# Latent attention: the first two score tiles of a round issued among the value tiles before it, eight exponential buffers; and an earlier place for the first batch's key parts

## The chip, the cores and the metric

The kernel runs on one core of a Trainium2 chip. The metric is the device time of one execution in microseconds (us), the median of the runs shown. One more execution was recorded by the hardware profiler; all rows below are from it.

## The reference, cut to what matters

The kernel is a four-layer decoder block: each layer has a gated cross attention and a feed-forward part. The change touches the attention of layers 1 and 2 ("latent attention") and, in layer 1 alone, the stage that makes its queries. For each of 16 batches there are 56 rows times 16 heads = 896 queries and 1500 context keys of width 64 (`kv_r` is the context with rotary positions applied):

```
q_r = jnp.einsum('bshq,hqr->bhsr', q_big, W_qr)
k_r = jnp.einsum('bld,hdr->bhlr', kv_r, W_kr)
scores = jnp.einsum('bhsr,bhlr->bhsl', q_r, k_r)
attn = jax.nn.softmax(scores, axis=-1)
ctx_c = jnp.einsum('bhsl,bld->bhsd', attn, kv_r)
```

The kernel folds the weights of keys and outputs into the queries and the output, so that scores are taken against `kv_r` itself and the softmax result times `kv_r` (with a column of ones, for the softmax's sum) is all that the attention has to make.

## The kernel before, in words

`latent_attention` goes through the 16 batches of a layer. The 1500 keys of a batch are 12 tiles of 125 (`KT = 12`), taken in two rounds of six (`ROUND = 6`; the code calls a round a `half`). The order on TensorE is written by hand:

- **Score part** of a round: six score tiles (`scores(b, t)`, L1797, L1800, L1803). Each is three pairs of matmuls with 64 rows of contraction; the two of a pair stand on different halves of the array's rows, one for each half of the 896 queries. Tiles 0 and 1 of a batch have a fourth pair (L1808), which adds minus the row maximum, held in `qM`. Scores go to `psS`, which has two buffers, so tile t+2 waits until ScalarE has taken the exponential of tile t (`exp`, L1876) into one of the six `w` buffers.
- **Value part** of a round: six value tiles (`attend`, L1819), 14 matmuls each with 125 rows of contraction and 64 output rows, two side by side on the array's columns. They read `w` and sum in `psO`.
- **Maxima of the next batch**: the row maxima are needed before a batch's scores can be completed. They are taken from 21 coarser score matmuls (`score_for_max`, L1769, `NX = 21`) for the batch that follows, in the gaps. `AFTER` says how many follow each score tile, `BETWEEN` how many stand behind the third value tile (`TURN = 2`). Number x stands on row half x mod 2 (for x below 18) and writes buffer x mod 3 of `psW`; VectorE reduces each (`maximum`, L1899), and a matmul waits for the reduction three before it. After the 21st, VectorE joins them (L1907), TensorE turns them (`turn_maxima`, L1785, in the second value part) and VectorE makes `qM` (L1916).
- **Output**: VectorE divides by the sums (`normalise`, L1922, L1925) once a batch's value tiles are done, TensorE turns the result (`turn_output`, L1827 and L1829, in the first value part of the next batch, into buffer 0 of `psW`), and ScalarE copies it (`take_output`, L1871).

GpSimd prepares the keys for two batches at a time: rotary products and sums (`rope_keys`, L1116, L1121), a difference (`differ_keys`, L1133), and a low part (`low_keys`, L1139, L1140); ScalarE copies a whole part (`whole_keys`, L1166) and a high part (`high_keys`, L1171, L1172). SyncE stores each part again with its halves exchanged (L1069) and loads the raw columns of the next two batches into `rawT` (`load_columns`, L1063) once the low part no longer needs them.

In layer 1 the first batch's keys and its 21 maxima are made in the stage ahead, `queries_plain`. There TensorE makes the queries in 16 steps n (`HP = 8`), ScalarE copies each result (L1369) and in between makes the whole part (behind n = 0), the high queries (n = 7, L1014) and the high keys (n = 8). GpSimd has the order low queries, low keys, value rows (`rope_rows`), `rope_keys(1)` for the next two batches. A stage ends when all engines have come to its end, and the next, `latent_attention`, begins then.

Of the kernel before, what the change touches and what calls it, by code (L numbers as in the profile page):

```python
# [1275 lines left out]
def queries_plain(nc, g, d, q, fold, w, first):  # L1276


    with ExitStack() as ctx:
# [16 lines left out]
        with nc.Block() as block:  # L1296

            @block.sync
            def _(sp):
                sp.wait_ge(rest.a_done, HP // 2)  # L1300
                first.load_mask(sp)
                first.store_whole(sp, 0)
                first.store_edges(sp, 0)
                first.store_high(sp, 0)
                first.store_low(sp, 0)
                first.load_columns(sp, 2)
                first.load_columns(sp, 3)

            @block.gpsimd
            def _(pool):  # L1310
                pool.wait_ge(norm.xn_ready, NT)
                first.rope_keys(pool, 0)
                first.differ_keys(pool, 0)
                first.fill(pool)
                pool.wait_ge(rest.a_done, HP // 2)
                first.empty_queries(pool, norm)
                first.low_queries(pool, q, 0)
                first.low_keys(pool, 0)
                first.rope_rows(pool, 0)
                first.rope_keys(pool, 1)  # L1320

            @block.tensor
            def _(pe):
                for n in range(rest.steps):
                    rest.tensor_step(pe, n)
                norm.tensor(pe)
                pe.wait_ge(norm.xnT_ready, NT)
                out_weights_tensor(pe, f, wkv, wo)
                pe.wait_ge(rest.a_ready, HP // 2)
                def queries(n):  # L1330
                    h, j = n // HP, n % HP
                    if n >= 2:
                        pe.wait_ge(q_taken, n - 1)
                    for c in range(CC):
                        last = pe.matmul(ps_q[:, n % 2, 0:HALF], aw[:, j, c, :, :], g.xnT[:, c, h * HALF:(h + 1) * HALF],
                                         start=(c == 0), stop=(c == CC - 1))
                    last.then_inc(q_done, 1)

                def score_for_max(x):
                    r, j, m = first.max_unit(x)  # L1340
                    if x == 18:
                        first.edges_here(pe, 0)
                    wait_from(pe, first.max_ready, x - 5)
                    pe.matmul(max_bank(x), first.max_queries(0, r, j), first.of_row(first.WHOLE, 0, r)[:, first.part(m)],
                              start=True, stop=True, tile_position=(64 * r, 0)).then_inc(first.max_scores, 1)

                x = 0
                for n in range(2 * HP):
                    queries(n)
                    if n == 2 * HP - 5:  # L1350
                        pe.wait_ge(f["taken"], HP)
                        first.whole_here(pe, 0)
                        pe.wait_ge(first.qh_ready, 1)
                    for _ in range(0 if n < 2 * HP - 5 else 4 if n < 2 * HP - 1 else 5):
                        score_for_max(x)
                        x += 1

            @block.scalar
            def _(act):
                for n in range(rest.steps):  # L1360
                    rest.scalar_step(act, n)
                    if n == 2:
                        norm.root(act)
                norm.scalar_tiles(act)
                out_weights_scalar(act, f, fold)
                for n in range(2 * HP):
                    h, j = n // HP, n % HP
                    act.wait_ge(q_done, n + 1)
                    act.copy(q[:, j, h * HALF:(h + 1) * HALF], ps_q[:, n % 2, 0:HALF]).then_inc(q_taken, 1)  # L1369
                    if n == HP - 1:  # L1370
                        act.wait_ge(q_taken, HP)
                        first.high_queries(act, q, 0)
                    if n == 0:
                        first.whole_keys(act, 0)
                    if n == HP:
                        first.high_keys(act, 0)

            @block.vector
            def _(dve):
                norm.vector(dve)  # L1380
                for x in range(MAX):
                    dve.wait_ge(first.max_scores, x + 1)
                    r, j, m = first.max_unit(x)
                    dve.tensor_reduce(parts[:, m, j:j + 1], max_bank(x), X, ALU.max).then_inc(first.max_ready, 1)
                dve.wait_ge(first.max_ready, MAX)
                dve.wait_ge(first.empty, 2)
                dve.tensor_reduce(first.mx[:, 0, 0:QTL], parts[:, :, :].rearrange("p m j -> p j m"), X, ALU.max).then_inc(first.maxima_ready, 1)
# [254 lines left out]
def latent_attention(nc, g, d, layer, q, n, magnitudes=None):  # L1642
# [5 lines left out]


    ROUND = KT // 2  # L1650
    AFTER = ((2, 2, 2, 0, 2, 2), (2, 2, 0, 2, 0, 3))
    BETWEEN = (2, 0)
    TURN = 2
    G8 = NH * S
    GH = G8 // 2
    QTL = G8 // 128
# [10 lines left out]
    with ExitStack() as ctx:  # L1667
# [7 lines left out]
        n.qM.append(a.sb("qM1", [128, 512], F32R))  # L1675
        val, ql, qM = n.val, n.ql, n.qM
        w = [nc.alloc_sbuf_tensor_at(f"latent{layer}_w{u}", [KP, G8], F32, offset=g.xnT_at + 4 * G8 * u) for u in range(2)]
        w += [a.sb(f"w{u}", [KP, G8]) for u in range(2, ROUND)]
        if not n.maxima_made:
            n.place_mask(a)  # L1680
        mask, mask_came = n.mask, n.mask_came
# [23 lines left out]
        with nc.Block() as block:  # L1705
# [54 lines left out]
            def _(pe):  # L1760
# [51 lines left out]
                def attend(b, t):  # L1812
# [3 lines left out]
                        wait_from(pe, o_ready, b)  # L1816
                    for c in range(QTL):
                        for r in range(0, 128, 64):
                            last = pe.matmul(sums[r:r + 64, c, :], w[t % ROUND][:, queries_of(c, r):queries_of(c, r) + 64], val[b % 2][:, t, :],  # L1819
                                             start=(t == 0 and c == 0), stop=(t == KT - 1), tile_position=(0, r), skip_group_check=True)  # L1820
                    if t % 2:
                        last.then_inc(av_done, 1)
# [1 line left out]
                def turn_output(b):  # L1824
# [5 lines left out]
                                         start=True, stop=True, tile_position=(0, e * 64))  # L1830
                    last.then_inc(out_turned, 1)

                keep_busy(pe, g, psO[:, 0:128], 6)
                if not n.maxima_made:
                    scores_for_max_alone()
                turn_maxima(0)
                for b in range(B):
                    ahead = b + 1 < B
                    x, turned_at = 0, None

                    def some_maxima(x, count):
                        for y in range(x, x + count):
                            if turned_at is not None and y % 3 == 0:
                                pe.wait_ge(out_taken, b)
                            score_for_max(b + 1, y)
                        return x + count

                    for half in range(2):
                        for i in range(ROUND):
                            scores(b, half * ROUND + i)  # L1850
                            if ahead:
                                x = some_maxima(x, AFTER[half][i])
                        for i in range(ROUND):
                            attend(b, half * ROUND + i)
                            if i == TURN and half == 0:
                                if b:
                                    if ahead:
                                        pe.wait_ge(max_ready, (b + 1) * NX + x)
                                    turn_output(b - 1)
                                    turned_at = x  # L1860
                                if ahead:
                                    x = some_maxima(x, BETWEEN[half])
                            if i == TURN and half == 1 and ahead:
                                turn_maxima(b + 1)
                turn_output(B - 1)

            @block.scalar
            def _(act):
# [3 lines left out]

                def exp(b, t):
                    act.wait_ge(scores_done, b * KT + t + 1)
                    wait_from(act, av_done, (b * KT + t - ROUND) // 2 + 1)
                    act.activation(w[t % ROUND][:, :].rearrange("p (h n) -> p h n", h=2), psS[0:KP, t % 2, :, 0:GH], ACT.Exp).then_inc(exp_done, 1)  # L1876

                n.high_queries(act, q, 1)
                for b in range(B):
# [15 lines left out]
            def _(dve):  # L1895
# [36 lines left out]

                if magnitudes is not None:
                    dve.memset(lanes[0][:, 0:1], 0.0).then_inc(lanes_summed, 1)
                dve.wait_ge(n.empty, 2)
                if not n.maxima_made:
                    for i in range(QTL):
# [3 lines left out]
                take_maxima(0)  # L1941
                for b in range(B):
                    ahead = b + 1 < B
                    if b:
                        normalise(b - 1)
                    if ahead:
                        for x in range(NX):
                            maximum(b + 1, x)
                        maxima(b + 1)
                        take_maxima(b + 1)  # L1950
# [1115 lines left out]
```

## Time and profile before

| | us |
|---|---|
| median of 3 runs | 1523.68 (1518.54 to 1523.92) |
| the profiled execution, its own time | 1518.28 |
| its span, first to last instruction | 1516.5 |
| granted TensorE clock, mean | 0.982 |

| engine | busy us | share of the span |
|---|---|---|
| TensorE matmuls | 1420.9 | 94% |
| TensorE weight loads | 1095.8 | 72% |
| VectorE | 875.5 | 58% |
| ScalarE | 675.4 | 45% |
| GpSimd | 664.1 | 44% |

The span is the time between the first and the last instruction; the profiled execution's own time is 1.8 us longer. Weight loads run beside matmuls. Matmul ends are modelled, so the start of one to the start of the next is the better measure of what one costs. Layer 1's latent attention takes about 389 us of the span and layer 2's about the same.

### The profile page before, as it was taken

The page shows a single profiled execution, that of the slowest core. Times are in us where ns is not written, and L with a number is a line of the kernel's source. Part 1 is how long each engine was busy: PE and PEld are TensorE (multiplying, and loading weights), DVE is VectorE, ACT ScalarE, POOL GpSimd, SP SyncE. Part 2 cuts the span into 40 slices and gives each one's busy share as a digit, 9 for nine tenths or more (in the row PEclk, how much of TensorE's full clock was granted, in tenths as well). Part 3 has the DMA queues.
Part 4 walks back from the last instruction along what each step waited for, and adds up shares of the span by engine and source line. Part 5 has one row for each costly group of instructions (what it writes and reads, how often), then busy time and mean ns, then how long its engine had stood idle before and what let it go on. Part 6 is the DMA issues. An engine that isn't in the chain of part 4 may idle for free. (4 is left out here: it accounts for less than half of the span.)

```text
span 1516.5 us, 41451 instructions
## 1 busy us (share of the span) xinstructions
PE 1420.9 (94%) x18048; PEld 1095.8 (72%) x18060; DVE 875.5 (58%) x1634; ACT 675.4 (45%) x1005; POOL 664.1 (44%) x480
## 2 busy tenths in 40 slices
PE   7899599999999999889998999999999999888998
PEld 4584488888888877667665788888888779755566
DVE  6852476767667626876556656566666253486112
ACT  4544355555455443643113555554554434355221
POOL 1206574657557200642966746575572026221101
PEclk9999899999999999999998999999999999999999
DMA  7243245435553112206041453245420030073202
GB/s 174 84 113 81 74 115 121 102 76 120 115 128 80 31 49 73 103 16 163 13 102 47 105 125 83 67 109 122 109 68 26 17 114 0 27 288 106 86 25 67
DMA packets 56868, 133.64 MB, mean 88 GB/s; under 512 B 17276, under 2 KB 34236, under 8 KB 55952
## 3 DMA queue, kind: packets, MB, share of 16 engines
q1 hardware_dynamic: 55920, 129.15, 32.6%
q8 instruction: 144, 2.36, 0.7%
q0 software_dynamic: 768, 1.84, 0.4%
q14 instruction: 36, 0.29, 0.1%
HBM read 87.54 MB, written 5.51 MB: 61 GB/s over the span
## 5 line engine op out<-in xcount | busy, mean ns | idle before, releaser
L1899 DVE TENSOR_REDUCE latent_parts<-latent_psW 128x1 f32<-128x500 f32 x630 | 386.1, 672 | 204.0 <-PE latent_psW L1769 203.9
L1876 ACT ACTIVATE latent_w<-latent_psS 125x896 f32<-125x896 f32 x384 | 339.6, 917 | 323.6 <-PE latent_psS L1808 178.7
L1819 PEld LDWEIGHTS latent_psO<-latent_val,latent_w 125*64 125x64 f32 x10752 | 323.8, 138 | 29.7 <-issue 15.6
L1819 PE MATMUL latent_psO<-latent_val,latent_w 125*64 125x65 f32 x10752 | 341.2, 223 | 0.0
L1797 PE MATMUL latent_psS<-latent_qh,latent_keys 64*125 64x448 f32 x768 | 190.8, 430 | 10.3 <-ACT latent_w L1876 7.2
L1116 POOL TENSOR_TENSOR latent_rawT<-latent_rawT,latent_ropeT 128x1000 f32<-128x1000 f32 x48 | 110.3, 2325 | 138.0 <-DMA latent_rawT<-in_ctx_cols 104.3
L1769 PE MATMUL latent_psW<-latent_keys,latent_qh 64*128 64x500 f32 x630 | 164.7, 413 | 2.0
L1803 PE MATMUL latent_psS<-latent_ql,latent_keys 64*125 64x448 f32 x768 | 161.2, 364 | 0.0
L1800 PE MATMUL latent_psS<-latent_qh,latent_keys 64*125 64x448 f32 x768 | 161.1, 364 | 0.0
L1797 PEld LDWEIGHTS latent_psS<-latent_qh,latent_keys 64*125 64x125 f32 x768 | 79.4, 182 | 64.7 <-ACT latent_w L1876 55.5
L1018 POOL TENSOR_TENSOR latent_ql<-latent_q,latent_qh 128x448 fp32r<-128x448 f32 x32 | 36.6, 1144 | 165.0 <-PE latent_psS L1803 157.2
L1769 PEld LDWEIGHTS latent_psW<-latent_keys,latent_qh 64*128 64x128 f32 x630 | 84.5, 185 | 33.1 <-DVE latent_parts L1899 12.7
L1803 PEld LDWEIGHTS latent_psS<-latent_ql,latent_keys 64*125 64x125 f32 x768 | 88.9, 183 | 8.0 <-issue 0.4
L1800 PEld LDWEIGHTS latent_psS<-latent_qh,latent_keys 64*125 64x125 f32 x768 | 89.0, 184 | 3.1
L1619 POOL TENSOR_TENSOR q_u_roped<-q_u_roped 128x448 f32<-128x448 f32 x48 | 54.1, 1148 | 56.2 <-DVE q_u_roped L1609 55.9
L1609 DVE TENSOR_TENSOR q_u_roped<-q_ps_g,q_rope 128x448 f32<-128x448 f32 x96 | 53.2, 618 | 43.2 <-PE q_ps_g L1534 21.7
L1148 POOL TENSOR_TENSOR latent_turned_half<-latent_raw,latent_rope 125x384 f32<-125x384 f32 x64 | 63.4, 1012 | 3.8 <-DMA latent_raw<-in_ctx 3.8
L1916 DVE TENSOR_TENSOR latent_qM<-latent_psW,latent_mask 32x512 fp32r<-32x512 f32 x64 | 43.5, 680 | 33.9 <-PE latent_psW L1785 32.9
L1157 POOL TENSOR_TENSOR latent_val<-latent_raw,latent_turned_half 125x768 f32<-125x768 f32 x32 | 58.9, 1840 | 5.8 <-PE latent_psO L1819 1.8
L1153 POOL TENSOR_TENSOR latent_raw<-latent_raw,latent_rope 125x768 f32<-125x768 f32 x32 | 58.8, 1837 | 2.4
L1983 PE MATMUL out_ps<-latent_fold,latent_q 128*112 128x256 f32 x256 | 57.4, 380 | 1.8 <-PEq L1705 1.8
L1121 POOL TENSOR_TENSOR latent_rawT<-latent_rawT 128x500 f32<-128x500 f32 x48 | 58.8, 1253 | 0.0
(438 smaller groups left out, 2328.4 us busy)
## 6 DMA issues: line engine op xcount, KB each, us to landing
latent_keys<-latent_keys SPq DMA_DIRECT2D x96, 375.0 KB, 5.0
latent_rawT<-in_ctx_cols SPq DMA_DIRECT2D x32, 375.0 KB, 7.0
latent_rawT<-in_ctx_cols SPq DMA_DIRECT2D x64, 187.5 KB, 7.0
latent_raw<-in_ctx SPq DMA_DIRECT2D x32, 375.0 KB
experts_wgu<-in_L_gu SPq DMA_DIRECT2D x8, 1024.0 KB, 14.9
ffn_wdn<-in_L_dn SPq DMA_DIRECT2D x8, 512.0 KB, 8.5
latent_lanes<-in_L_lanes SPq DMA_DIRECT2D x32, 96.0 KB, 3.2
latent_ropeT<-in_rope_kT SPq DMA_DIRECT2D x4, 750.0 KB, 10.3
```

What stands on the lines that cost most here:

```text
L1116: pool.tensor_tensor(x[:, :, at], x[:, :, at], self.ropeT[:, :, at], ALU.mult).then_inc(self.product, 1)
L1121: pool.tensor_tensor(x[:, 0, at], x[:, 0, at], x[:, 1, at], ALU.add).then_inc(self.keys_roped, 1)
L1148: last = pool.tensor_tensor(self.turned_half[:, :, lo:lo + 32], self.raw[b % 2][:, :, hi:hi + 32], self.rope[:, 1, :, lo:lo + 32], ALU.mult)
L1153: pool.tensor_tensor(self.raw[b % 2][:, :, :], self.raw[b % 2][:, :, :], self.rope[:, 0, :, :], ALU.mult).then_inc(self.roped, 1)
L1157: pool.tensor_tensor(self.val[b % 2][:, :, 0:DC], self.raw[b % 2][:, :, :], self.turned_half[:, :, :], ALU.add).then_inc(self.val_ready, 1)
L1769: pe.matmul(psW[:, x % 3, 0:THIRD], n.max_queries(b, r, j), n.of_row(n.WHOLE, b, r)[:, n.part(m)], start=True, stop=True, tile_position=(6 ...
L1797: pe.matmul(to(r), n.of_row(n.HIGH, b, r)[:, at], rows(n.own(b), r), start=opens, stop=False, tile_position=(64 * r, 0), skip_group_check= ...
L1800: pe.matmul(to(r), n.of_row(n.LOW, b, r)[:, at], rows(n.own(b), r), start=False, stop=False, tile_position=(64 * r, 0), skip_group_check=True)
L1803: last = pe.matmul(to(r), n.of_row(n.HIGH, b, r)[:, at], rows(ql[b % 2], r), start=False, stop=not opens, tile_position=(64 * r, 0), skip_ ...
L1819: last = pe.matmul(sums[r:r + 64, c, :], w[t % ROUND][:, queries_of(c, r):queries_of(c, r) + 64], val[b % 2][:, t, :], start=(t == 0 and c ...
L1876: act.activation(w[t % ROUND][:, :].rearrange("p (h n) -> p h n", h=2), psS[0:KP, t % 2, :, 0:GH], ACT.Exp).then_inc(exp_done, 1)
L1899: dve.tensor_reduce(parts[:, m, j:j + 1], psW[:, x % 3, 0:THIRD], X, ALU.max).then_inc(max_ready, 1)
```

## The change

The hand-written order of `latent_attention` becomes: the first two score tiles of every round are issued behind the fourth value tile of the round before (`AHEAD = 2`, `TURN = 3`, `two_ahead`), each followed by two maxima (`BETWEEN`), so a score part has four tiles left. `AFTER` holds 2, 1, 2, 2 and 2, 1, 2, 1 maxima for those. The maxima run as one sequence across batches: the first four of a batch are now issued in the second value part two batches ahead of it. `turn_maxima` moves to behind the second value tile (`OUT = 1`). There are eight `w` buffers (`UNREAD`), and VectorE takes the first four maxima ahead of `normalise`. In `queries_plain` the high keys are copied behind n = 2, GpSimd makes the low keys ahead of the low queries, SyncE stores the edges of the queries last, and the 21 maxima begin one step earlier.

```diff
@@ queries_plain
                 first.store_whole(sp, 0)
-                first.store_edges(sp, 0)
                 first.store_high(sp, 0)
                 first.store_low(sp, 0)
                 first.load_columns(sp, 2)
                 first.load_columns(sp, 3)
+                first.store_edges(sp, 0)
...
+                first.low_keys(pool, 0)
                 first.low_queries(pool, q, 0)
-                first.low_keys(pool, 0)
...
-                    if n == 2 * HP - 5:
+                    if n == 2 * HP - 6:
...
-                    for _ in range(0 if n < 2 * HP - 5 else 4 if n < 2 * HP - 1 else 5):
+                    for _ in range(0 if n < 2 * HP - 6 else 4 if n < 2 * HP - 3 else 3):
...
-                    if n == HP:
+                    if n == 2:
                         first.high_keys(act, 0)
@@ latent_attention
     ROUND = KT // 2
-    AFTER = ((2, 2, 2, 0, 2, 2), (2, 2, 0, 2, 0, 3))
-    BETWEEN = (2, 0)
-    TURN = 2
+    AHEAD = 2
+    UNREAD = ROUND + AHEAD
+    AFTER = ((2, 1, 2, 2), (2, 1, 2, 1))
+    BETWEEN = ((2, 2), (2, 2))
+    OUT, TURN = 1, 3
...
+                def some_maxima(count, turned=0):
+                    nonlocal made
+                    for _ in range(count):
+                        b, x = 1 + made // NX, made % NX
+                        if b == B:
+                            return
+                        if turned and x % 3 == 0:
+                            pe.wait_ge(out_taken, turned)
+                        score_for_max(b, x)
+                        made += 1
+
+                def two_ahead(b, half, turned=0):
+                    for i in range(AHEAD):
+                        scores(b, half * ROUND + i)
+                        some_maxima(BETWEEN[half][i], turned)
...
+                two_ahead(0, 0)
                 for b in range(B):
...
                     for half in range(2):
-                        for i in range(ROUND):
+                        for i in range(AHEAD, ROUND):
                             scores(b, half * ROUND + i)
-                            if ahead:
-                                x = some_maxima(x, AFTER[half][i])
+                            some_maxima(AFTER[half][i - AHEAD], b if half else 0)
                         for i in range(ROUND):
                             attend(b, half * ROUND + i)
-                            if i == TURN and half == 0:
+                            if half == 0 and i == TURN:
                                 if b:
-                                    if ahead:
-                                        pe.wait_ge(max_ready, (b + 1) * NX + x)
+                                    wait_from(pe, max_ready, NX + made)
                                     turn_output(b - 1)
...
+                                two_ahead(b, 1, b)
+                            if half == 1 and b + 1 < B:
+                                if i == OUT:
+                                    turn_maxima(b + 1)
+                                if i == TURN:
+                                    two_ahead(b + 1, 0)
...
-                    wait_from(act, av_done, (b * KT + t - ROUND) // 2 + 1)
-                    act.activation(w[t % ROUND][:, :].rearrange("p (h n) -> p h n", h=2), psS[0:KP, t % 2, :, 0:GH], ACT.Exp).then_inc(exp_done, 1)
+                    wait_from(act, av_done, (b * KT + t - UNREAD) // 2 + 1)
+                    act.activation(w[(b * KT + t) % UNREAD][:, :].rearrange("p (h n) -> p h n", h=2), psS[0:KP, t % 2, :, 0:GH], ACT.Exp).then_inc(exp_done, 1)
...
+                    if ahead:
+                        for x in range(early):
+                            maximum(b + 1, x)
                     if b:
                         normalise(b - 1)
                     if ahead:
-                        for x in range(NX):
+                        for x in range(early, NX):
                             maximum(b + 1, x)
```

How the order moves on TensorE, in the second value part of layer 1's first batch. L1819 (L1821 in the changed kernel) is a value tile, L1785 (L1787) the turn of the maxima; behind the third value tile before:

```order
L1819 MATMUL latent_psO<-latent_val_55_1378,latent_w_70_1876 64x65 x14
L1785 MATMUL latent_psW<-all_ident,latent_mx_1377 32x128
L1819 MATMUL latent_psO<-latent_val_55_1378,latent_w_71_1877 64x65 x14
L1819 MATMUL latent_psO<-latent_val_55_1378,latent_w_72_1878 64x65 x14
L1819 MATMUL latent_psO<-latent_val_55_1378,latent_w_73_1879 64x65 x14
L1797 MATMUL latent_psS<-latent_qh_66_1870,latent_keys_50_1373 125x448 x2
L1800 MATMUL latent_psS<-latent_qh_66_1870,latent_keys_59_1383 125x448 x2
```

The turn stood behind the third value tile, and the next batch's scores (L1797) behind the sixth. Below, the first value part of the second batch as the changed kernel has it: four value tiles (L1821), the turned output (L1829, L1831), then two score tiles (L1799 to L1805) with a pair of maxima (L1771) behind each, and the fifth value tile.

```order
L1821 MATMUL latent_psO<-latent_val_65_1869,latent_w_75_1881 64x65 x14
L1829 MATMUL latent_psW<-all_ident,latent_osb_1884 128x128 x3
L1831 MATMUL latent_psW<-all_ident,latent_osb_1884 64x64 x2
L1799 MATMUL latent_psS<-latent_qh_66_1870,latent_keys_50_1373 125x448 x2
L1802 MATMUL latent_psS<-latent_qh_66_1870,latent_keys_59_1383 125x448 x2
L1805 MATMUL latent_psS<-latent_ql_68_1872,latent_keys_50_1373 125x448 x2
L1771 MATMUL latent_psW<-latent_keys_62_1866,latent_qh_67_1871 128x500 x2
L1799 MATMUL latent_psS<-latent_qh_66_1870,latent_keys_50_1373 125x448 x2
L1802 MATMUL latent_psS<-latent_qh_66_1870,latent_keys_59_1383 125x448 x2
L1805 MATMUL latent_psS<-latent_ql_68_1872,latent_keys_50_1373 125x448 x2
L1771 MATMUL latent_psW<-latent_keys_62_1866,latent_qh_67_1871 128x500 x2
L1821 MATMUL latent_psO<-latent_val_65_1869,latent_w_1874 64x65 x14
```

At this place stood, before, one pair of maxima (L1769) behind the turned output and no score tile. The second value part has the same two tiles, each with its fourth pair, two value tiles behind the turned maxima.

On GpSimd, in `queries_plain`: L1018 makes the low queries, L1139 and L1140 the low keys, L1148 begins the value rows.

```order
-L1018 TENSOR_TENSOR latent_ql_52_1375<-latent_q,latent_qh_1381 128x448
 L1139 TENSOR_TENSOR latent_keys_59_1383<-latent_rawT_1077,latent_keys_50_1373 128x250
 L1140 TENSOR_TENSOR latent_keys_59_1383<-latent_rawT_1077,latent_keys_50_1373 128x1250
+L1018 TENSOR_TENSOR latent_ql_52_1375<-latent_q,latent_qh_1381 128x448
 L1148 TENSOR_TENSOR latent_turned_half_1374<-latent_raw_35_1079,latent_rope_1078 125x12x32 x2
```

The low keys no longer stand behind the low queries, which wait for the eighth query copy.

## Rows read from the trace of the kernel before

**Rows 1.** One batch: length; PE, PEld, DVE, ACT, POOL busy; PEclk, DMA, GB/s.
```profile
343.22:367.57 24.35, 24.05 (x445) 19.81 (x442) 16.48 (x29) 11.62 (x14) 15.40 (x11) 1.00 0.60 134
```

**Rows 2.** The list of waits, whole span (total us, times, longest).
```profile
PEld latent_psS L1797 <- ACT latent_w L1876: 55.5, 137, 0.8
```

**Rows 3.** The timeline of a second score part (start, us, engine, line).
```profile
331.71 0.47 PE L1797 MATMUL latent_psS<-latent_qh,latent_keys 64*125 64x448 f32 x2
...
332.42 0.39 PE L1769 MATMUL latent_psW<-latent_keys,latent_qh 64*128 64x500 f32 x2
...
332.62 1.75 ACT L1876 ACTIVATE latent_w<-latent_psS 125x896 f32<-125x896 f32 x2 [3.29 <-PE latent_psS L1803]
332.64 0.36 PE L1797 MATMUL latent_psS<-latent_qh,latent_keys 64*125 64x448 f32 x2
...
333.25 0.88 PE L1769 MATMUL latent_psW<-latent_keys,latent_qh 64*128 64x500 f32 x2
...
333.67 0.66 PE L1797 MATMUL latent_psS<-latent_qh,latent_keys 64*125 64x448 f32 x2
```

**Rows 4.** The timeline of the second value part and what follows it.
```profile
337.80 2.67 PE L1819 MATMUL latent_psO<-latent_val,latent_w 125*64 125x65 f32 x84
...
340.40 0.28 PE L1785 MATMUL latent_psW<-all_ident,latent_mx 128*32 128x128 f32 x1
...
342.15 1.47 DVE L1930 TENSOR_REDUCE latent_lanes<-latent_lanes 48x1 f32<-48x513 f32 x2
...
343.22 0.47 PE L1797 MATMUL latent_psS<-latent_qh,latent_keys 64*125 64x448 f32 x2
...
343.54 0.19 DVE L1922 RECIPROCAL latent_rec<-latent_psO 128x7 f32<-128x7 f32 x1
...
344.55 3.61 DVE L1899 TENSOR_REDUCE latent_parts<-latent_psW 128x1 f32<-128x500 f32 x6 [0.17 <-PE latent_psW L1769]
```

**Rows 5.** The timeline of the first value part of a batch.
```profile
349.69 2.67 PE L1819 MATMUL latent_psO<-latent_val,latent_w 125*64 125x65 f32 x84
...
352.30 0.55 PE L1827 MATMUL latent_psW<-all_ident,latent_osb 128*128 128x128 f32 x3
...
353.04 0.49 PE L1769 MATMUL latent_psW<-latent_keys,latent_qh 64*128 64x500 f32 x2
353.15 0.53 ACT L1871 COPY latent_q<-latent_psW 128x448 f32<-128x448 f32 x1 [2.30 <-PE latent_psW L1829]
...
353.46 2.67 PE L1819 MATMUL latent_psO<-latent_val,latent_w 125*64 125x65 f32 x84
...
356.06 0.47 PE L1797 MATMUL latent_psS<-latent_qh,latent_keys 64*125 64x448 f32 x2
```

**Rows 6.** The whole keys' copy and store (timeline), and their stores' landing (by line).
```profile
326.44 1.45 ACT L1166 CAST latent_keys<-latent_rawT 128x1500 fp32r<-128x1500 f32 x1
...
327.91 1.11 SPq L1069 DMA_DIRECT2D latent_keys<-latent_keys  x2
...
DMA to landing us min/median/max: 3.6/5.0/7.2
```

**Rows 7.** The timeline of the end of layer 1's query stage.
```profile
127.45 2.40 POOL L1133 TENSOR_TENSOR latent_rawT<-latent_rawT 128x1250 f32<-128x1250 f32 x1
...
129.91 0.53 ACT L1369 COPY latent_q<-q_ps_q 128x448 f32<-128x448 f32 x1 [0.62 <-PE q_ps_q L1335]
...
139.36 0.40 ACT L1171 CAST latent_keys<-latent_rawT 128x250 fp32r<-128x250 f32 x1
...
139.66 1.24 ACT L1172 CAST latent_keys<-latent_rawT 128x1250 fp32r<-128x1250 f32 x1
...
145.66 4.88 SPq L1063 DMA_DIRECT2D latent_rawT<-in_ctx_cols  x6
...
157.48 6.78 POOL L1116 TENSOR_TENSOR latent_rawT<-latent_rawT,latent_ropeT 128x1000 f32<-128x1000 f32 x3 [7.29 <-DMA latent_rawT<-in_ctx_cols]
...
168.55 2.90 PE L220 MATMUL latent_psO<-all_ident 128*128 128x128 f32 x12 [14.88 <-PEq L1296]
```

More of the change, by code:

```diff
@@ L1677, in latent_attention @@
         w = [nc.alloc_sbuf_tensor_at(f"latent{layer}_w{u}", [KP, G8], F32, offset=g.xnT_at + 4 * G8 * u) for u in range(2)]
-        w += [a.sb(f"w{u}", [KP, G8]) for u in range(2, ROUND)]
+        w += [a.sb(f"w{u}", [KP, G8]) for u in range(2, UNREAD)]
         if not n.maxima_made:
@@ L1818, in attend @@
                         for r in range(0, 128, 64):
-                            last = pe.matmul(sums[r:r + 64, c, :], w[t % ROUND][:, queries_of(c, r):queries_of(c, r) + 64], val[b % 2][:, t, :],
+                            last = pe.matmul(sums[r:r + 64, c, :], w[(b * KT + t) % UNREAD][:, queries_of(c, r):queries_of(c, r) + 64], val[b % 2][:, t, :],
                                              start=(t == 0 and c == 0), stop=(t == KT - 1), tile_position=(0, r), skip_group_check=True)
@@ L1831, in turn_output @@
                     last.then_inc(out_turned, 1)
+                made = 0
+                def some_maxima(count, turned=0):
[12 more added lines that the diff above has]
+                        some_maxima(BETWEEN[half][i], turned)
                 keep_busy(pe, g, psO[:, 0:128], 6)
@@ L1836, in _ @@
                 turn_maxima(0)
+                two_ahead(0, 0)
                 for b in range(B):
[L1838 to L1846, printed above, removed]
                     for half in range(2):
-                        for i in range(ROUND):
+                        for i in range(AHEAD, ROUND):
                             scores(b, half * ROUND + i)
-                            if ahead:
-                                x = some_maxima(x, AFTER[half][i])
+                            some_maxima(AFTER[half][i - AHEAD], b if half else 0)
                         for i in range(ROUND):
                             attend(b, half * ROUND + i)
-                            if i == TURN and half == 0:
+                            if half == 0 and i == TURN:
                                 if b:
-                                    if ahead:
-                                        pe.wait_ge(max_ready, (b + 1) * NX + x)
+                                    wait_from(pe, max_ready, NX + made)
                                     turn_output(b - 1)
[L1860 to L1864, printed above, removed]
+                                two_ahead(b, 1, b)
[4 more added lines that the diff above has]
+                                    two_ahead(b + 1, 0)
                 turn_output(B - 1)
@@ L1934, in _ @@
                     dve.memset(lanes[0][:, 0:1], 0.0).then_inc(lanes_summed, 1)
+                early = sum(BETWEEN[0])
                 dve.wait_ge(n.empty, 2)
```

## The prediction, made before the changed kernel was run

> **What bounds the kernel now.** I read the stretch view first, one batch wide: of 24.35 us TensorE's matmuls are busy 24.05, at a granted clock of 1.00, the higher of its two levels (2.4 GHz), and no other engine passes 16.5 [rows 1]. Modelled ends hide short stops in that, so I turned to the list of waits: before the first matmul of a score tile TensorE's weight load waited 137 times for an exponential, 55.5 us in all [rows 2]. The timeline then shows where. The start of one group to the start of the next gives the price of each.
>
> From the second score part [rows 3]: a score tile right behind a value tile takes 0.71 us (331.71 to 332.42), one behind other score work 0.61 (332.64 to 333.25), and a pair of maxima 0.22. The exponential begins 0.20 after its tile's last pair and takes 0.87 (1.75 for two). The third tile starts only at 333.67, 1.96 after the first, because there are two score buffers.
>
> A batch is four parts: score part 1, 343.22 to 349.69, 6.47 us; value part 1, 349.69 to 356.06, 6.37; score part 2, 331.71 to 337.80, 6.09; value part 2, 337.80 to 343.22, 5.42 [rows 3 to 5]. Together 24.35, as the window says. Three value tiles take 2.60, so 0.87 each; the turned output takes 0.74 (352.30 to 353.04); a pair of maxima ahead of a value tile takes 0.42 (353.04 to 353.46) instead of 0.22 [rows 4, 5].
>
> Without a wait score part 1 would be 0.71 + 5 x 0.61 + two fourth pairs at 0.20 + five pairs of maxima at 0.22 + 0.20 to the value tile = 5.46, and part 2, which has no fourth pairs and also five places for its maxima (a lone one takes a place as a pair does, since the two of a pair run side by side), 5.06. So 1.01 and 1.03 us of waits stand in a batch, some 61 us over 30 batches, which is the size of the 55.5 us in the list. That is what the first edit can reach. These waits come from a loop of TensorE and ScalarE in the score part; in the value parts ScalarE is nearly idle.
>
> The second edit aims at one stop: TensorE idles 14.88 us before layer 1's attention starts at 168.55 [rows 7]. The stage could not end before GpSimd's rotary products, which began at 157.48 after 7.29 us of waiting for the columns' load, issued from 145.66.
>
> **The change, term by term: one batch.** Matmuls, exponentials, reductions and DMAs are the same in number; only places change.
>
> Score part 1 keeps four tiles: 0.71 + 3 x 0.61 + four places of maxima 0.88 + 0.20 = 3.62. Waits that stay: the third tile is ready at 0.71 + 0.22 + 0.61 + 0.22 = 1.76, but its buffer is free at 1.96 as now [rows 3], so 0.20, and 0.10 for a first pair that starts afresh (0.71 against 0.61). The fourth needs the second exponential, free 0.87 after the first one's 1.96, so 2.83, and is ready at 2.89. VectorE starts on maxima 1.33 after the part's start, behind the normalisation (343.22 to 344.55), at 0.60 each (3.61 for six) [rows 4]; the seventh maximum needs the fourth reduction, at 3.73, when TensorE is there at about 3.6: 0.15. Sum 4.1. Score part 2, without the normalisation: 3.9.
>
> Value part 1: 6.37 + two tiles, 1.22 + one more pair of maxima, 0.22 = 7.8. The maximum that needs buffer 0 waits for ScalarE's copy of the output, which ends 1.38 after the turned output began (352.30 to 353.68) [rows 5]; TensorE comes to it at 0.74 + 0.71 = 1.45. This cover is thin; without it some 0.2 us would be lost. The exponentials behind that copy have two value tiles, 1.74 us, to finish.
>
> Value part 2: 5.42 + 0.71 + 0.61 + two fourth pairs 0.40 + two pairs of maxima 0.44 + 0.20 to the value tile = 7.8. The fourth pairs need the row maxima: turned after two value tiles (1.74), ready 1.75 later (340.40 to 342.15) [rows 4], so 3.5; wanted at about 4.3. In layer 1 VectorE then sums magnitudes for 1.47 (to 5.0), and the first reduction ends at 5.6, just as the fourth maximum, which needs its buffer, comes up at 5.6. Normalisation now queues behind four reductions, done by 7.4 of 7.8.
>
> Sum 4.1 + 7.8 + 3.9 + 7.8 = 23.6 against 24.35: **0.75 us a batch**. Two tiles leave each layer's last batch and enter its first, which cancels, so I count 14 batches a layer: 28 x 0.75 = 21 us.
>
> Where the removed 2.0 us a batch go: 0.75 is gained, 0.75 stays as the waits just listed (0.45 in part 1, 0.3 in part 2), and 0.5 is new work, one more place of maxima (0.2) and one more trip from value tiles to score tiles and back (0.1 + 0.2).
>
> That trip is a price seen twice in the rows, 0.71 against 0.61 going in and 0.42 against 0.22 coming out [rows 3, 5]. The Trainium skill, in "TensorEngine Tiling (Array Packing)", Key Properties, says that changing the tiling mode, not just the tile, drains TensorE. That speaks against the change, which switches between 64-row and 64-column tiles once more a batch; by the rows it costs 0.3 us, 8 us in all, and a count without it would give 8 us more gain.
>
> Unknown costs, from both sides: the remaining waits may be nothing (the sum of work is 22.8, a gain of 1.5 a batch, 43 us), if the third tile's buffer comes free sooner; or all of the gain may go to waits behind VectorE, 0.75 more a batch, gain 0. A loss below that has its own mechanism, below. I take 0.75, since each term is a start-to-start time of the same neighbours.
>
> **The query stage.** The high keys' copy moves behind the third query copy, which ends at 130.44 (129.91 + 0.53); its input is ready at 129.85 [rows 7]. It takes 1.54 (139.36 to 140.90), so it ends at 131.98. From its end to the columns' issue there were 4.76 us (140.90 to 145.66): low keys on GpSimd and stores on SyncE, now with nothing queued ahead of them. Issue at 136.74; landed 11.82 later (145.66 to 157.48) at 148.56. GpSimd meanwhile makes low queries and value rows; it was done with those and the low keys at 150.19 (157.48 - 7.29), and the low keys, which are most of the 4.76 us, are now out of that chain, so it still waits for the columns. From there to the next stage 11.07 (157.48 to 168.55): 159.6. Gain **8.9 us**. If GpSimd were not sooner than 150.19, 7.3. It can't exceed the 14.88 that TensorE idles. The edges are stored behind the columns now, and are needed only by the 19th maximum, in the last query step. ScalarE's next query copy is pushed back by at most the 1.54 us, against which the queries have two result buffers.
>
> **Sum.** 1518.28 - 21 - 8.9 = 1488.4, against the profiled execution's own time. That lies at the foot of the runs shown (median 1523.68, two of three at 5.5 us above it), so I say 1489. A change of 0.5%, 7.6 us, is about what a measurement of this kernel tells from none.
>
> **Rivals.**
> 1. *Nearly all waits go.* The exponentials' loop no longer binds; for it speaks that ScalarE is busy 11.6 of 24.35 us. Against it, the third tile's 1.96 is a latency of one tile and one exponential. 1518.3 - 43 - 8.9 = 1466.
> 2. *VectorE paces the new parts.* Seven reductions of 0.60 behind a normalisation end 5.5 us after score part 1 began, later than the part itself; if backlog is handed on instead of worked off in the value tiles, the latent gain is 0: 1509. Against: each value part leaves it 1.7 us and more before the next score part.
> 3. *Slower.* The first maximum of an even batch moves about a score and a value part ahead, and all of TensorE stands behind it if the whole keys' exchanged store has not landed. Now the copy starts 7.6 us into the even batch ahead of its pair (326.44, the batch having begun 6.47 + 6.37 before 331.71), the store is issued at 9.1 and lands by 17.3 even at the longest 7.2 [rows 6]; the new place is 4.1 + 7.8 + 3.9 and then four value tiles, the turned maxima and a tile, 4.6: 20.4. To pay back 30 us on 7 such places a layer it would have to wait 2.1 each, so land past 22.5; at past that the kernel is slower, 1526 at 2.7 each. Nothing seen comes near.
> 4. *The clock falls* with a denser TensorE: it is granted 1.00 here with matmuls 99% busy, so there is little density to add. If the two attentions (778 us) ran one per cent longer for it, that would cost 8 us: 1497.
>
> **How the numbers follow.** Forecast (latent gain 12 to 32 us) 0.66; rival 1 0.13; rival 2 or the like 0.14; rival 4 0.03; slower or no change 0.04. The range 1466 to 1507 leaves out the far side of rivals 1 and 2 and rival 3, some 0.15. Rival 2's 1509 is still below 1516, so faster by over 0.5% has 0.92, the same 0.05, slower 0.03.
>
> **What would show it.** In the profile after: a batch of 23.6 us; score parts of 4.1 and 3.9; value parts of 7.8; 15 to 25 us left of weight loads waiting for exponentials; layer 1's attention starting at about 159.6 with an idle of some 6 before it; the columns' issue near 136.7. Wrong would make it: a value tile cut by score tiles that costs over 0.3 more, score parts over 4.5 with VectorE as the releaser, or the first maximum waiting for a store.

## The result, and the profile after

The changed kernel takes 1507.02 us, median of 4 runs (1505.62 to 1508.24), against 1522.10 before (4 runs, one more than in the table above, 1518.54 to 1523.92). The ratio is 0.9905 with a 95% interval of 0.9888 to 0.9922: faster by 0.95%, 15 us, where I had forecast 1489. That lies 0.02 us outside the range of 1466 to 1507. The profiled execution took 1505.62 us, span 1503.8.

The query stage did what was forecast. The timeline of the changed kernel there (start, us, engine, line; compare [rows 7]):

```profile
129.16 0.40 ACT L1171 CAST latent_keys<-latent_rawT 128x250 fp32r<-128x250 f32 x1
...
135.51 4.91 SPq L1063 DMA_DIRECT2D latent_rawT<-in_ctx_cols  x6
...
147.64 6.84 POOL L1116 TENSOR_TENSOR latent_rawT<-latent_rawT,latent_ropeT 128x1000 f32<-128x1000 f32 x3 [3.33 <-DMA latent_rawT<-in_ctx_cols]
...
158.41 2.90 PE L220 MATMUL latent_psO<-all_ident 128*128 128x128 f32 x12 [5.28 <-PEq L1296]
```

Layer 1's attention starts at 158.41 instead of 168.55. Of these 10.1 us, 1.2 had come in stages that the change does not touch (the keys' difference, L1133, starts at 126.27 instead of 127.45), so 8.9 are the stage's. Of the 1.2, 0.8 go with the clock and not with the change: between 60 and 80 us the profile before has a mean granted clock of 0.91, this one 1.00, and run 12 below, the changed kernel again, has 0.91 and starts L1133 at 127.07.

The latent attention did not. In the list of waits (total us, times, longest; compare [rows 2]):

```profile
PEld latent_psS L1799 <- ACT latent_w L1886: 25.4, 70, 0.8
...
PEld latent_psO L1821 <- issue: 23.3, 96, 0.3
...
PEld latent_psW L1771 <- DVE latent_parts L1909: 20.2, 61, 0.4
```

One more line of the same list for the kernel before:

```profile
PEld latent_psW L1769 <- DVE latent_parts L1899: 12.7, 32, 0.4
```

Score tiles wait for exponentials 25.4 us instead of 55.5, just above the forecast ("15 to 25"). Maxima wait for reductions 20.2 us, where the kernel before had 12.7, a line that the prediction did not read. The stops called "issue" are one of 0.24 us ahead of each run of value tiles that follows maxima, and a batch now has three such runs instead of two; they are idle time of the weight loads, and not all of it delays the matmuls. Yet one batch, in the stretch view (length first, then busy us of PE, PEld, DVE, ACT, POOL; compare [rows 1]), is only 0.11 us shorter:

```profile
311.19:335.43 24.24, 24.24 (x446) 20.31 (x443) 16.58 (x28) 14.45 (x17) 14.45 (x11) 1.00 0.38 91
```

The timeline of this batch, first score part 1 and its end:

```profile
311.19 0.47 PE L1799 MATMUL latent_psS<-latent_qh,latent_keys 64*125 64x448 f32 x2
...
314.64 0.79 PE L1771 MATMUL latent_psW<-latent_keys,latent_qh 64*128 64x500 f32 x2
314.95 0.18 PEld L1771 LDWEIGHTS latent_psW<-latent_keys,latent_qh 64*128 64x128 f32 x1 [0.32 <-DVE latent_parts L1909]
315.36 3.35 PEld L1821 LDWEIGHTS latent_psO<-latent_val,latent_w 125*64 125x64 f32 x112 [0.23 <-issue]
...
319.52 0.47 PE L1799 MATMUL latent_psS<-latent_qh,latent_keys 64*125 64x448 f32 x2
...
320.24 0.47 PE L1771 MATMUL latent_psW<-latent_keys,latent_qh 64*128 64x500 f32 x2
...
320.68 2.44 DVE L1909 TENSOR_REDUCE latent_parts<-latent_psW 128x1 f32<-128x500 f32 x4 [4.03 <-PE latent_psW L1771]
...
321.10 0.80 PE L1771 MATMUL latent_psW<-latent_keys,latent_qh 64*128 64x500 f32 x2
...
321.42 0.18 PEld L1771 LDWEIGHTS latent_psW<-latent_keys,latent_qh 64*128 64x128 f32 x1 [0.33 <-DVE latent_parts L1909]
321.83 1.71 PEld L1821 LDWEIGHTS latent_psO<-latent_val,latent_w 125*64 125x64 f32 x56 [0.23 <-issue]
...
323.62 0.47 PE L1799 MATMUL latent_psS<-latent_qh,latent_keys 64*125 64x448 f32 x2
...
327.38 1.85 PE L1821 MATMUL latent_psO<-latent_val,latent_w 125*64 125x65 f32 x56
...
331.16 0.47 PE L1799 MATMUL latent_psS<-latent_qh,latent_keys 64*125 64x448 f32 x2
...
333.64 1.85 PE L1821 MATMUL latent_psO<-latent_val,latent_w 125*64 125x65 f32 x56
...
335.43 0.47 PE L1799 MATMUL latent_psS<-latent_qh,latent_keys 64*125 64x448 f32 x2
```

The four parts against the forecast: score part 1 4.17 (4.1), value part 1 8.26 (7.8), score part 2 3.76 (3.9), value part 2 8.05 (7.8). The miss of 0.6 us stands in the two value parts. The row at 321.42 shows one reason: the fourth maximum of the group waits 0.33 us for the reduction of the first, whose buffer it needs. The first reduction began at 320.68, 0.44 after its matmul, and takes 0.61, while TensorE brings the second pair only 0.86 after the first. The same happens at 314.95, at the end of score part 1.

### The profile page after: what moved, and what is told of

It reads as the page before. It is cut to its first block and busy times, and to the rows that moved or that the text cites. A ratio compares the mean times of both kernels' runs of the same rounds, so it can differ in the third digit from the quotient of the medians.

```text
span 1503.8 us, 41448 instructions
## 1 busy us (share of the span) xinstructions
PE 1428.9 (95%) x18048; PEld 1112.1 (74%) x18060; DVE 876.4 (58%) x1634; ACT 677.6 (45%) x1005; POOL 664.5 (44%) x480
## 5 line engine op out<-in xcount | busy, mean ns | idle before, releaser
L1821 PEld LDWEIGHTS latent_psO<-latent_val,latent_w 125*64 125x64 f32 x10752 | 326.5, 138 | 36.9 <-issue 23.3
L1821 PE MATMUL latent_psO<-latent_val,latent_w 125*64 125x65 f32 x10752 | 348.3, 223 | 0.0
L1771 PE MATMUL latent_psW<-latent_keys,latent_qh 64*128 64x500 f32 x630 | 175.6, 406 | 0.0
L1799 PE MATMUL latent_psS<-latent_qh,latent_keys 64*125 64x448 f32 x768 | 166.5, 418 | 2.2 <-ACT latent_w L1886 1.6
L1805 PE MATMUL latent_psS<-latent_ql,latent_keys 64*125 64x448 f32 x768 | 146.3, 364 | 0.2 <-issue 0.2
L1802 PE MATMUL latent_psS<-latent_qh,latent_keys 64*125 64x448 f32 x768 | 145.8, 365 | 0.0
L1771 PEld LDWEIGHTS latent_psW<-latent_keys,latent_qh 64*128 64x128 f32 x630 | 92.2, 185 | 30.8 <-DVE latent_parts L1909 20.2
L1799 PEld LDWEIGHTS latent_psS<-latent_qh,latent_keys 64*125 64x125 f32 x768 | 74.6, 182 | 41.1 <-ACT latent_w L1886 25.4
L1018 POOL TENSOR_TENSOR latent_ql<-latent_q,latent_qh 128x448 fp32r<-128x448 f32 x32 | 36.7, 1146 | 153.9 <-PE latent_psS L1805 150.7
L1805 PEld LDWEIGHTS latent_psS<-latent_ql,latent_keys 64*125 64x125 f32 x768 | 75.9, 183 | 6.0
L1802 PEld LDWEIGHTS latent_psS<-latent_qh,latent_keys 64*125 64x125 f32 x768 | 75.8, 184 | 4.3 <-issue 0.9
L1148 POOL TENSOR_TENSOR latent_turned_half<-latent_raw,latent_rope 125x384 f32<-125x384 f32 x64 | 63.1, 1010 | 4.0 <-DMA latent_raw<-in_ctx 4.0
L1881 ACT COPY latent_q<-latent_psW 128x448 f32<-128x448 f32 x32 | 17.1, 533 | 99.4 <-PE latent_psW L1831 99.4
```

The costliest lines, as they stand in the source:

```text
L1148: last = pool.tensor_tensor(self.turned_half[:, :, lo:lo + 32], self.raw[b % 2][:, :, hi:hi + 32], self.rope[:, 1, :, lo:lo + 32], ALU.mult)
L1771: pe.matmul(psW[:, x % 3, 0:THIRD], n.max_queries(b, r, j), n.of_row(n.WHOLE, b, r)[:, n.part(m)], start=True, stop=True, tile_position=(6 ...
L1799: pe.matmul(to(r), n.of_row(n.HIGH, b, r)[:, at], rows(n.own(b), r), start=opens, stop=False, tile_position=(64 * r, 0), skip_group_check= ...
L1802: pe.matmul(to(r), n.of_row(n.LOW, b, r)[:, at], rows(n.own(b), r), start=False, stop=False, tile_position=(64 * r, 0), skip_group_check=True)
L1805: last = pe.matmul(to(r), n.of_row(n.HIGH, b, r)[:, at], rows(ql[b % 2], r), start=False, stop=not opens, tile_position=(64 * r, 0), skip_ ...
L1821: last = pe.matmul(sums[r:r + 64, c, :], w[(b * KT + t) % UNREAD][:, queries_of(c, r):queries_of(c, r) + 64], val[b % 2][:, t, :], start=( ...
```

## Experiments

Medians and ratios go by the runs; a batch is given as start to start in layer 1's middle.

**Each half of the change alone.** Run 1 takes `queries_plain` of the changed kernel into the kernel before, run 2 `latent_attention`.

> Only the query stage's edits, latent attention as before. My reading of the changed kernel's trace: layer 1's attention begins 10.1 us earlier, of which 1.2 us was already there before the query stage, so 8.9 us come from these edits; expected time 1518.3 - 8.9 = 1509.4 in the profiled run, ratio 0.994. Rival: the query stage gives nearly all of the 15 us and the latent order nothing or a loss; then some 1506, ratio 0.990.

> Only the latent attention's edits, the query stage as before. My reading: a batch of 24.2 instead of 24.35 us, some 3 us in all, so 1515 and ratio 0.998. What I forecast blind was 23.6 us a batch and 1497. Rival: the latent edits lose time, over 1519.

Run 1: 1510.40 us, ratio 0.9926 (0.9896 to 0.9955). In its timeline the attention starts where the prediction put it, 159.6:

```profile
159.61 2.90 PE L220 MATMUL latent_psO<-all_ident 128*128 128x128 f32 x12 [5.28 <-PEq L1296]
```

Run 2: 1517.57 us, ratio 0.9978 (0.9962 to 0.9994), a batch of 24.24. Of the 15 us the latent order gives about 3 (interval 1 to 6) and the query stage about 10 (7 to 16), in which its 8.9 lie. Which of the query stage's four edits matter was not tested one by one.

**Which engine holds TensorE: halved reductions, halved exponentials.** The same edit in both kernels leaves out half of each maximum's columns, so that VectorE has less to do and TensorE the same:

```diff
-dve.tensor_reduce(parts[:, m, j:j + 1], psW[:, x % 3, 0:THIRD], X, ALU.max).then_inc(max_ready, 1)
+dve.tensor_reduce(parts[:, m, j:j + 1], psW[:, x % 3, 0:THIRD // 2], X, ALU.max).then_inc(max_ready, 1)
```

> The changed kernel with the maxima's reductions on VectorE reading 250 of their 500 columns, so that a reduction takes about 0.35 instead of 0.61 us and the maxima are of half the keys only; TensorE's work is the same. Theory A, the lost 0.6 us a batch is the wait of the last maximum of a group for the reduction three before it: two score tiles in the first value part fall from 2.31 to about 2.0, score part 1 from 4.17 to about 3.85, the batch from 24.24 to 23.5. Theory B, it is the price of changing between score and value tiles: those stay, batch 24.1 or more.

> The kernel before with the same halved reductions (maxima of half the keys). If the wait for reductions is new with the change, the batch stays within 0.2 us of 24.35; if it was as large before, it falls by as much as in the changed kernel, 0.6 us or more, and the change has not moved the bound to VectorE.

Times 1486.42 (changed) and 1502.76 (before), one run each. One batch of each, stretch view:

```profile
309.25:332.77 23.52, 23.52 (x446) 20.05 (x442) 11.68 (x28) 14.47 (x17) 14.67 (x11) 1.00 0.39 94
```

```profile
316.41:340.13 23.72, 23.72 (x446) 19.54 (x442) 11.40 (x29) 14.36 (x17) 14.72 (x10) 1.00 0.33 82
```

Theory A holds for the changed kernel: 23.52, as expected, and its two score tiles in the value part lose the wait (timeline; 317.33 to 319.37 is 2.04, against 2.31):

```profile
317.33 0.47 PE L1799 MATMUL latent_psS<-latent_qh,latent_keys 64*125 64x448 f32 x2
...
318.89 0.55 PE L1771 MATMUL latent_psW<-latent_keys,latent_qh 64*128 64x500 f32 x2
...
319.37 0.45 PE L1821 MATMUL latent_psO<-latent_val,latent_w 125*64 125x65 f32 x8
```

But the kernel before falls nearly as much, to 23.72. So VectorE held it too, for 0.64 us a batch; that the wait for reductions is new with the change is refuted. The exponentials were treated in the same way, alone and together with the reductions; the first ones of a layer stay whole, so that each `w` buffer is filled once (here the line of the kernel before; in the changed one `UNREAD` stands for `ROUND`):

```diff
-act.activation(w[t % ROUND][:, :].rearrange("p (h n) -> p h n", h=2), psS[0:KP, t % 2, :, 0:GH], ACT.Exp).then_inc(exp_done, 1)
+act.activation(w[t % ROUND][:, :].rearrange("p (h n) -> p h n", h=2)[:, :, 0:GH if b * KT + t < ROUND else GH // 2], psS[0:KP, t % 2, :, 0:GH if b * KT + t < ROUND else GH // 2], ACT.Exp).then_inc(exp_done, 1)
```

> The changed kernel with each exponential (all but the first eight of a layer) made of half its columns, so that the other half of the weights is that of an earlier tile and ScalarE takes about 0.55 instead of 0.92 us. The 24.24 us of a batch hold, by my sum, 22.8 of work, some 0.7 of waits for reductions (seen with them halved) and 0.5 to 0.7 of waits for exponentials in the two score parts. So score parts of 3.9 and 3.5 and a batch of 23.7. Rival: what is left is the price of the trips between value and score tiles; then the batch stays at 24.1.

> The kernel before with the same halved exponentials. With reductions halved its batch was 23.73, so of its 2.04 us of waits 0.6 are VectorE's and 1.4 ScalarE's: with exponentials halved I expect 23.0 to 23.3 a batch. Rival: the two hide one another, so that it falls by 0.5 or less.

> The changed kernel with exponentials and reductions halved: what TensorE's order costs with neither engine in the way. By my sum 22.8 us a batch. If the added trips cost more than the 0.3 counted, 23.1 or more.

> The kernel before with both halved: by my sum 22.3 us a batch. The difference between this run and the changed kernel with both halved is the work that the new order adds, 0.5 us by my sum; over 0.8 would make the trips a cause of the missed gain in their own right.

Times 1492.85 and 1492.01 with the exponentials halved, 1468.97 and 1471.16 with both halved (changed, before; one run each). One batch with both halved, of the changed kernel and of the kernel before:

```profile
305.53:328.28 22.75, 22.75 (x445) 20.41 (x441) 11.67 (x28) 10.30 (x17) 15.19 (x12) 1.00 0.41 98
```

```profile
307.93:330.61 22.68, 22.68 (x445) 20.04 (x442) 11.39 (x29) 10.30 (x17) 15.90 (x12) 1.00 0.36 90
```

The four cases of each kernel, us a batch (median over layer 1's middle batches):

| | full | reductions halved | exponentials halved | both halved |
|---|---|---|---|---|
| before | 24.36 | 23.72 | 23.50 | 22.70 |
| changed | 24.25 | 23.51 | 23.83 | 22.78 |
| gain of the change | 0.11 | 0.21 | -0.33 | -0.08 |

Read along the rows: in the kernel before, halving the exponentials frees 0.86 us, in the changed one 0.42. So the change did take half of ScalarE's hold. Halving the reductions frees 0.64 before and 0.74 after, and on top of halved exponentials 0.80 and 1.05. VectorE's hold grew: each value part now brings two pairs of maxima 0.86 to 1.06 us apart where the first had one pair and the second none, and score part 1 ends with a waiting one. Read down the last column: the changed kernel comes to 22.78, the 22.8 of my sum with all its trips counted, so the rival that the trips eat the gain is out as the main cause. The kernel before comes to 22.70 where my sum had 22.3. That is not yet TensorE's own order, for score tiles still wait for exponentials there, and hardly any more in the changed kernel (lists of waits, whole span, before and changed):

```profile
PEld latent_psS L1797 <- ACT latent_w L1876: 16.9, 76, 0.4
```

```profile
PEld latent_psS L1799 <- ACT latent_w L1886: 2.3, 6, 0.4
```

16.9 us are 0.5 a batch, the size of what my sum lacks. So the 0.08 between the two is not the price of the added work, and my 0.5 for it stands unrefuted. Of the four expectations on record, only that of the changed kernel with both halved was met; the others were 0.1 to 0.4 us a batch too low. Where exponentials are halved the new order is the slower one, by 0.33.

**Moving the wait.** Run 9 takes one maximum out of the group that waits:

```diff
-    AFTER = ((2, 1, 2, 2), (2, 1, 2, 1))
-    BETWEEN = ((2, 2), (2, 2))
+    AFTER = ((2, 1, 2, 2), (2, 2, 2, 1))
+    BETWEEN = ((2, 2), (2, 1))
```

> The changed kernel with one maximum moved out of the two score tiles of the first value part (two and one behind them instead of two and two) into the second score part (2, 2, 2, 1). Theory: the fourth maximum of such a group waits for the first one's reduction; without it the two tiles take 2.03 instead of 2.29 us, as with halved reductions, and the second score part, where a lone maximum becomes a pair ahead of a tile that waits for its exponential anyway, stays at 3.8. A batch of 24.0, some 7 us less than the changed kernel, 1499. Rival: what is taken from one place is paid at the other, since VectorE's rate sets both; then 24.2 and 1506.

1506.21 us, ratio 0.9891 (0.9872 to 0.9911), against 0.9896 (0.9876 to 0.9915) of the changed kernel in run 12, and a batch of 24.13: in time the rival. The two tiles in value part 1 fell by 0.42 us, from 2.29 to 1.87, but score part 2 rose from 3.77 to 4.08, because the fourth and the sixth maximum of that part now wait as the other one had (timeline of that part):

```profile
327.63 0.81 PE L1771 MATMUL latent_psW<-latent_keys,latent_qh 64*128 64x500 f32 x2
327.95 0.18 PEld L1771 LDWEIGHTS latent_psW<-latent_keys,latent_qh 64*128 64x128 f32 x1 [0.34 <-DVE latent_parts L1909]
...
329.12 0.18 PEld L1771 LDWEIGHTS latent_psW<-latent_keys,latent_qh 64*128 64x128 f32 x1 [0.34 <-DVE latent_parts L1909]
```

**One tile ahead.** Both with eight `w` buffers:

```diff
-    AHEAD = 2
-    AFTER = ((2, 1, 2, 2), (2, 1, 2, 1))
-    BETWEEN = ((2, 2), (2, 2))
+    AHEAD = 1
+    AFTER = ((2, 1, 2, 2, 1), (2, 1, 2, 2, 2))
+    BETWEEN = ((2,), (2,))
```

That is run 10; run 11 differs from it in one maximum:

```diff
-    AFTER = ((2, 1, 2, 2, 1), (2, 1, 2, 2, 2))
-    BETWEEN = ((2,), (2,))
+    AFTER = ((2, 1, 2, 2, 1), (2, 1, 2, 2, 1))
+    BETWEEN = ((3,), (2,))
```

> One score tile ahead in each value part instead of two, with one pair of maxima; score parts of five tiles with 2, 1, 2, 2, 1 and 2, 1, 2, 2, 2 maxima. No group in a value part is then longer than two maxima, which the three buffers take without a wait, and the score parts have fewer tiles than before to wait for exponentials. By the rows: score parts 4.9 and 5.0, value parts 7.1 and 6.9, a batch of 23.8, 1494. Rival: two tiles ahead are needed to keep ScalarE's loop from binding; then each score part is over 5.3 and the batch 24.3 or more.

> As the run with one tile ahead, but three maxima behind the tile in the second value part, one for each buffer, and 2, 1, 2, 2, 1 in both score parts. The last maximum of a score part then needs the fifth reduction of it and not the sixth: score part 0.3 to 0.5 shorter, the value part 0.2 longer for one more place; a batch of 23.6 to 23.7. Rival: no difference to that run.

> The changed kernel once more, beside the three reordered ones on one chip: 1506, ratio 0.990.

Run 10: 1505.63 us, ratio 0.9889 (0.9868 to 0.9910), in time no different from the changed kernel, 1506.68 in run 12; its batch is 24.15, not the 23.8 that I expected. Its value parts came as expected (6.97 and 6.80 us), its second score part takes 5.36 instead of 5.0. Run 11, with that part's last maximum moved to a third, free buffer in the value part: 1499.29 us (1497.80 to 1503.74), ratio 0.9855 (0.9829 to 0.9881); the part takes 4.81 and the batch, in the stretch view, 23.90:

```profile
309.25:333.15 23.90, 23.90 (x445) 19.99 (x442) 16.59 (x28) 14.45 (x17) 14.52 (x10) 1.00 0.34 84
```

All four of its runs lie below the lowest of run 12 (1506.01), though the two intervals overlap a little. It is the fastest version here; its batch missed my 23.6 to 23.7 by 0.2.

## Why the prediction was wrong

- **Direction and the query stage: right.** 8.9 us forecast and measured, 159.6 forecast for the start and 159.61 in run 1. The landing took 12.13 us (135.51 to 147.64) where I had 11.82, and the way from there to the next stage 10.77 (to 158.41) where I had 11.07; that the two cancel is luck, of 0.3 us.
- **Score parts: right in sum.** 4.1 + 3.9 forecast, 4.17 + 3.76 measured. In part 1 the last maximum's wait was 0.4 us and not 0.15 (the last pair and the step to the value tile took 0.72, 314.64 to 315.36, against 0.32 without a wait, in the second value part of run 3); a cheaper step to the value tiles (0.1 instead of 0.2) and a shorter wait for the buffer (0.12 instead of 0.20) hid most of it.
- **Value parts: the step that failed.** Two terms, 7.8 and 7.8 us, were mis-sized: 8.26 and 8.05. What I put at nothing is the wait of the fourth maximum of each group for the reduction of the first, whose buffer it needs. In part 1 I checked buffer 0 against ScalarE's copy, and VectorE only for a backlog handed on, but not against this reduction. In part 2 I had it end at 5.6, "just as the fourth maximum" comes up, and so counted no wait. By run 9 the wait in part 1 is 0.42 us (2.29 to 1.87; halved reductions take off 0.26 of it), and in part 2 halved reductions take off 0.21 (2.49 to 2.28). The other differences are small: the score tile behind the turned output took 0.72 and not 0.61; each of the three runs of two value tiles in part 2 took 1.78 and not 1.74; the last pair of maxima ahead of value tiles took, without a wait, 0.32 and not 0.42. The gain of 0.75 us a batch so shrank to 0.11, and 21 us to 3.
- **What bounds the latent attention: half right.** I put the 2.0 us of waits down to the loop of TensorE and ScalarE. By the table, halved exponentials free 0.86 to 1.02 of it and halved reductions 0.64 to 0.80; the change reaches only the first. The last 0.4 is what my sum of 22.3 lacks against 22.70, with waits for exponentials of that size still in the list.
- **Rivals.** Number 2, VectorE paces the new parts, 1509 with a chance of 0.14, was the one that came, though the waits stand in the value parts' groups and at the end of score part 1 rather than in a backlog handed on. Its 1509 is 2 us from the result. The slower one (stores landing late) and the clock (1.00 in the batch) did not show. A third candidate was the price of changing the tiling mode, for which I had quoted the Trainium skill's "TensorEngine Tiling (Array Packing)", Key Properties, on the drain. The trace has 0.72 for a score tile behind the turned output against 0.61, but just as much, 0.72 (313.08 to 313.80), for one that follows a wait without any change of mode, so it does not tell a drain from a fresh start. Coming out costs 0.1 more (0.32 against 0.22). With both engines relieved the changed kernel took the 22.8 of my sum, so the trips don't carry the miss.
- **The whole.** Layer 1's attention, first score tile to last value tile, took 386.5 us instead of 388.2 and layer 2's 386.2 instead of 389.2. In the profiled executions some 2 us went the other way in the stages after layer 2's attention, which the change does not touch: 313.4 us instead of 311.2, at a mean granted clock of 0.97 instead of 0.98. Run 1, with the latent attention of before, also has 313.5 and 0.97 there, so the new order is not needed for it. The medians are 15 us apart.

What stays open: what the new order's added work costs, beyond the 0.08 us a batch measured with waits left in the kernel before; and the price of each edit in the query stage.

## What to carry to other kernels

A wait that is named after one engine may hide a second engine that would stop TensorE almost as long; halve both, one at a time and together, before counting a wait as gain. For work that goes through a ring of buffers, check each place against the reduction that many places before, also inside a new group, not only the backlog between stages. And where a stage ends with a barrier, the gain of an earlier DMA can be read off the chain of start times alone: it came out to 0.1 us here, with two of its terms 0.3 off in opposite directions.

## What the runs showed of the hardware

Halving the columns did not halve the instructions: a reduction of 500 columns took 670 ns and one of 250 418; an exponential of 896 columns 918 ns and one of 448 546. By the difference, an estimate, 166 and 174 ns of them are fixed, and the table bounds the two engines' hold from below. When the second matmul of a pair waits, the two row halves run on out of step: in run 9, after the wait at 327.95, the next tile's first matmuls start at 327.97 and 328.28, one each, and its last ones at 328.49 and 328.71; the exponential begins at 329.11, 0.40 after the later of these. In the step before, with both halves together, it had begun 0.41 after the last pair.
